# The causal mask of a two-stage attention kernel: added by VectorE in its pass over the scores instead of by a matrix product

## The chip, the cores and the metric

One Trainium2 chip, one core. The metric is the device time of one launch in microseconds (us). Engines: PE is TensorE's product stream and PEld its weight loads, DVE is VectorE, ACT ScalarE, POOL GpSimd, SP the engine whose queue issues all DMAs here.

## The reference, cut to what matters

Input x is [2, 1024, 512], in fp32. It is normalised over its last dimension; from it an attention block (16 heads of 128, 4 key and value heads, layer norm with gain and bias and rotary embedding on q and k, causal softmax, output projection) and a gated feed-forward net of width 1408 with integer weights are computed, and x + attention x silu(feed-forward) is returned.

```python
q = _layernorm(q, qn_g, qn_b); k = _layernorm(k, kn_g, kn_b)
q = q * cos + _rotate_half(q) * sin; k = k * cos + _rotate_half(k) * sin
scores = jnp.einsum('bhqd,bhkd->bhqk', q, k) / jnp.sqrt(jnp.float32(D))
causal = jnp.triu(jnp.ones((s, s), dtype=bool), k=1)
scores = jnp.where(causal, -jnp.inf, scores)
weights = jax.nn.softmax(scores, axis=-1)
attn = jnp.einsum('bhqk,bhkd->bhqd', weights, v)
```

## The kernel before, in words

Every fp32 operand of a product is split into a high and a low part, and each product is made as three (high x high, high x low, low x high).

`ffn_block` is the first stage, up to about 360 us: it normalises x, computes the feed-forward net and leaves the gate, the turned x and the turned attention weights in HBM. The change does not touch it.

`attention_block` is the second stage. It makes B x HKV = 8 passes, one for each batch and key head (`it`). A pass has eight tiles of 128 positions (n) and eight units (u): head h = u mod 4, half = u div 4 of the query positions; a unit has four tiles (t) of 128 query rows. A query tile sees `cols(t, u)` = (4 half + t + 1) x 128 keys, 128 to 1024. The steps of a pass, by the names that the orders use:

- `qkv n`: products of x tile n with the weights of the pass into a slot of `s_ps` (L1192, L1193); ACT copies v and the heads (L1025, L1028), DVE takes the low part of v (L1080).
- `stats`, `nbias`, `norm`, `scale`, `shift`, `rope`: layer norm and rotary embedding of the five heads of tile n on DVE, POOL and ACT; `scale` uses `rows`, the gains, which DVE multiplies once by D^-0.5 for q (L1071).
- `turn n`: five transposes into a slot (L1200), split by ACT and DVE into `q`, `k_low`, `k_high` (L1041, L1042, L1125, L1126).
- `S u.t`: scores of one query tile into a slot of `s_ps`. Per part (512 keys) three products over `c1` columns (L1212); `cols` is rounded up to a multiple of 256, so t = 2 has 512 columns in its last part for 384 seen ones, and t = 0 has 256 for 128. A fourth product in the last part, identity x `maskb` in bf16 over 128 columns (L1215), adds -3e38 above the diagonal. DVE finds the negated maximum of each row, `nmax` (L1130); ACT writes exp(s + nmax) to `pbuf` with its row sum in `lsum` (L1050). `pbuf` has two buffers, taken by u mod 2; ACT waits, at t = 0, until the transposes of unit u - 2 have read it (`pt_turned`).
- `T u.j`: transposes of the weights for key block j, up to four of 128x128 (L1228; an unseen block takes `zeros`); ACT copies (L1057), DVE takes the low part (L1136), into a ring of three `pT`. `T u.0` waits for the unit's last exponential.
- `PV u.j`: three products with v into `a_ps` (L1239).
- `sums u` (POOL) inverts `lsum`; `row u` and `spread u` (SP) send it through HBM to every partition as `lb`; `a u` multiplies it in: DVE (L1143), ACT (L1065), POOL (L1012).
- `out i`: 12 products with the output weights into `y_ps` (L1254), added up on DVE; the fourth pass of a batch finishes and stores.

S, qkv and turn share the two slots of `s_ps` in PE's order (`slot_of`, `held_by`). `wait_for_slot` makes PE wait for what ends the use two before: for an S that is `exp_done`, for qkv `vlo_done`, for turn `qklo_done`.

The order of the work is written out by hand for each engine: `PE_ORDER`, `ACT_ORDER`, `DVE_ORDER`, `POOL_ORDER`, `SP_ORDER`. Each is the list of steps of one pass, walked once per pass; ">" behind a step means that of the next pass (">>" the one after), "<" that of the pass before. Each engine works through its list strictly in order and waits on semaphores.

The constants (`ident`, `identb`, `maskb`, `zeros`) are made on POOL at the start of the stage, while the first weights are loaded.

```python
wide = -(-cols(t, u) // 256) * 256
for part in range(half + 1):
    c1 = min(wide - part * HALF * P, HALF * P)
```

## Time and profile before

| | us |
|---|---|
| three runs, median (lowest to highest) | 1526.86 (1524.73 to 1530.43) |
| the profiled execution: its time | 1526.21 |
| the profiled execution: span, first to last instruction | 1524.4 |
| PE busy (share of the span) | 1400.0 (92%) |
| DVE busy | 1050.0 (69%) |
| ACT busy | 779.7 (51%) |
| POOL busy | 550.7 (36%) |
| chain that ended last: PE's share | 67% |

The profile is of one execution. Its time is 1.8 us more than its span, the work around the first and the last instruction. A busy time is the sum of an engine's instruction times without overlap; products are pipelined, so PE can be busy without being at its peak, and two starts tell more than one duration. The granted clock is TensorE's, as a share of 2.4 GHz. The chain that ended last is followed back from the last instruction, each time to what released it.

### The profile page before, as it was taken

The numbers are of one execution on the slowest core, as the hardware profiler recorded it, in microseconds if no ns is written. First come the engines' busy times: TensorE is split into PE (matmuls) and PEld (weight loads), VectorE is DVE, ScalarE is ACT, GpSimd is POOL, SyncE is SP. The second block draws the span as 40 slices with busy tenths as digits, with TensorE's granted clock in tenths as the row PEclk, the third lists the DMA queues.
The fourth block names the chain that finished last, engine by engine and source line by source line (L and its number), as shares of the span: only waits on it lengthen the run. The fifth ranks groups of instructions, "written<-read, shape, count | busy, mean of one in ns | idle before, by whom it ended". The sixth has DMA issues, their size and how long they took to land.

```text
span 1524.4 us, 22098 instructions
## 1 busy us (share of the span) xinstructions
PE 1400.0 (92%) x7650; PEld 1162.2 (76%) x7650; DVE 1050.0 (69%) x2364; ACT 779.7 (51%) x1732; POOL 550.7 (36%) x607
## 2 busy tenths in 40 slices
PE   4886898992689999999999999999999999999896
PEld 3665787882567888888888888888888888888785
DVE  5664444441658867876877779798778778887865
ACT  2321333341356656665566565656656565665552
POOL 1111222221535335434443543444354345435311
PEclk9998999997799999999999999999999999999998
DMA  5223555665135115313510533272053025311322
GB/s 155 80 83 112 174 206 205 221 219 182 56 90 143 46 54 140 92 42 94 136 56 29 152 132 105 77 200 84 29 139 112 28 63 153 90 30 42 94 87 83
DMA packets 118603, 164.33 MB, mean 108 GB/s; under 512 B 18656, under 2 KB 68320, under 8 KB 117984
## 3 DMA queue, kind: packets, MB, share of 16 engines
q1 hardware_dynamic: 118496, 162.96, 35.2%
q8 instruction: 60, 0.98, 0.3%
q14 instruction: 47, 0.39, 0.1%
HBM read 125.05 MB, written 37.88 MB: 107 GB/s over the span
## 4 chain that ended last, share of the span: by engine, by line
PE 67%; DVE 4%; ACT 1%; issue 1%; POOL 1%; SPq 1%; DMA 0%; POOLq 0%; DVEq 0%; ACTq 0%
PE s_ps L1212 15%; PE a_ps L1239 13%; PE y_ps L1254 12%; PE s_ps L1192 11%; PE t_ps L1228 8%; PE s_ps L1193 6%; PE s_ps L1200 2%; PE s_ps L1215 1%; DVE q L1125 1%; SPq L914 1%; DVE lb L1143 1%; ACT pbuf L1050 1%; DVE pT L1136 0%; DMA wT<-wqkvT_scratch 0%; DVE nmax L1130 0%
## 5 line engine op out<-in xcount | busy, mean ns | idle before, releaser
L1192 PE MATMUL s_ps<-wT,xt 128*128 128x512 f32 x768 | 275.6, 401 | 25.8 <-DMA wT<-wqkvT_scratch 25.8
L1057 ACT CAST pT<-t_ps 128x512 fp32r<-128x512 f32 (+2 forms) x384 | 188.1, 501 | 177.7 <-PE t_ps L1228 175.3
L1050 ACT ACTIVATE pbuf<-s_ps,nmax 128x256 f32<-128x256 f32 (+7 forms) x256 | 190.2, 745 | 116.9 <-DVE nmax L1130 114.2
L1130 DVE TENSOR_REDUCE nmax<-s_ps 128x1 f32<-128x256 f32 (+7 forms) x256 | 192.1, 753 | 73.4 <-PE s_ps L1215 71.8
L1136 DVE TENSOR_TENSOR pT<-t_ps,pT 128x512 fp32r<-128x512 f32 (+2 forms) x384 | 216.2, 574 | 38.1 <-ACT pT L1057 38.0
L1212 PE MATMUL s_ps<-k_low,q 128*128 128x512 f32 (+1 forms) x768 | 209.5, 384 | 13.2 <-DVE k_low L1126 9.7
L1193 PE MATMUL s_ps<-wT,xt 128*128 128x256 f32 x768 | 215.2, 280 | 0.0
L1239 PE MATMUL a_ps<-pT,v_low 128*128 128x512 f32 (+2 forms) x768 | 207.0, 381 | 5.8 <-DVE lb L1143 3.3
L1254 PE MATMUL y_ps<-woT,aT 128*128 128x512 f32 x768 | 194.2, 402 | 6.4 <-POOL aT L1012 4.0
L1192 PEld LDWEIGHTS s_ps<-wT,xt 128*128 128x128 f32 x768 | 145.3, 189 | 58.0 <-issue 26.2
L1228 PE MATMUL t_ps<-ident,pbuf 128*128 128x128 f32 x1152 | 183.0, 274 | 3.0 <-DVE pT L1136 1.6
L1012 POOL TENSOR_TENSOR aT<-lb,aT 128x512 fp32r<-128x512 f32 x64 | 100.4, 1570 | 212.4 <-ACT aT L1065 212.4
L1254 PEld LDWEIGHTS y_ps<-woT,aT 128*128 128x128 f32 x768 | 141.8, 191 | 36.2 <-DVE yacc L1154 4.3
L1212 PEld LDWEIGHTS s_ps<-k_low,q 128*128 128x128 f32 x768 | 127.8, 192 | 32.7 <-DVE k_low L1126 13.3
L1228 PEld LDWEIGHTS t_ps<-ident,pbuf 128*128 128x128 f32 x1152 | 135.3, 141 | 22.8 <-ACT pbuf L1050 4.0
L1193 PEld LDWEIGHTS s_ps<-wT,xt 128*128 128x128 f32 x768 | 146.1, 190 | 0.0
L257 POOL TENSOR_TENSOR hT<-hf,hT 128x512 fp32r<-128x512 f32 x44 | 56.8, 1291 | 229.3 <-ACT hT L424 229.3
L1239 PEld LDWEIGHTS a_ps<-pT,v_low 128*128 128x128 f32 x768 | 123.8, 191 | 19.8 <-DVE lb L1143 5.5
L1035 ACT ACTIVATE heads<-heads,nbias,rstd 128x128 f32<-128x128 f32 x320 | 130.3, 489 | 7.2 <-DVE nbias L1100 7.2
L998 POOL TENSOR_TENSOR rotated<-heads,sin_sb 128x320 f32<-128x320 f32 x128 | 110.3, 883 | 57.9 <-DVE heads L1119 54.8
L577 PE MATMUL gu<-xT,wgT 128*128 128x512 f32 (+1 forms) x396 | 107.1, 418 | 18.8 <-DVE wuT L477 8.8
L1006 POOL TENSOR_TENSOR linv<-lsum,minus_one 128x4 f32<-128x4 f32 x64 | 67.4, 1054 | 138.5 <-ACT pbuf L1050 138.4
(106 smaller groups left out, 2273.4 us busy)
## 6 DMA issues: line engine op xcount, KB each, us to landing
xt<-xT_scratch SPq DMA_DIRECT2D x64, 512.0 KB, 4.2
wT<-wqkvT_scratch SPq DMA_DIRECT2D x48, 512.0 KB, 6.6
lb<-l_scratch SPq DMA_DIRECT2D x64, 256.0 KB, 3.9
woT<-woT_scratch SPq DMA_DIRECT2D x32, 512.0 KB, 5.5
wqkvT_scratch<-stage SPq DMA_DIRECT2D x24, 512.0 KB, 2.9
xT_scratch<-xT SPq DMA_DIRECT2D x4, 2048.0 KB, 7.1
woT_scratch<-stage SPq DMA_DIRECT2D x16, 512.0 KB, 2.9
raw<-in_wqkv SPq DMA_DIRECT2D x24, 256.0 KB, 3.4
```

Of the source, the lines that this page charges most:

```text
L998: last = pool.tensor_tensor(r[:, :, s, :], y[:, :, 1 - s, :], sine, ALU.mult)
L1035: last = act.activation(y, y, ACT.Identity, bias=nbias[:, n % 2, h:h + 1], scale=rstd[:, n % 2, h:h + 1])
L1050: act.activation(weights(u, t, 0, cols(t, u)), s_ps[:, slot, 0:cols(t, u)], ACT.Exp, bias=nmax[:, u % 2, t:t + 1], scale=1.0, accum_out=ls ...
L1057: act.copy(pT[:, k % PT_RING, 0, c:], t_ps[:, k % 2, c:]).then_inc(pthi_done, 1)
L1130: dve.tensor_reduce(nmax[:, u % 2, t:t + 1], s_ps[:, slot, 0:cols(t, u)], AX_X, ALU.max, negate=True).then_inc(max_done, 1)
L1136: dve.tensor_tensor(pT[:, k % PT_RING, 1, c:], t_ps[:, k % 2, c:], pT[:, k % PT_RING, 0, c:], ALU.subtract).then_inc(ptlo_done, 1)
L1192: pe.matmul(s_ps[:, slot, 0:REP * D], lhs, wT[:, wp, c, 0:REP * D], start=first, stop=final)
L1193: last = pe.matmul(s_ps[:, slot, REP * D:KV_COLS], lhs, wT[:, wp, c, REP * D:], start=first, stop=final)
L1212: last = pe.matmul(s_ps[:, slot, part * 512:part * 512 + c1], q[:, qp, h, i * P:(i + 1) * P], keys, start=n == 0, stop=n == 2 and part != ...
L1228: last = pe.transpose(t_ps[:, k % 2, t * P:(t + 1) * P], src, ident[:, :])
L1239: last = pe.matmul(a_ps[:, c:], v_place(it, j, vp), pT[:, k % PT_RING, pp, c:], start=j == 0 and n == 0, stop=j == blocks_of(u) - 1 and n ...
L1254: last = pe.matmul(y_ps[:, :], aT[:, ap, h, t * P:(t + 1) * P], woT[:, wp, h, :], start=h == 0 and ap == wp == 0, stop=h == REP - 1 and ap ...
```

## The change

The mask is no longer a product. DVE's pass over the scores now reads them together with a mask operand `hide` (bf16, 896 columns of 0 and then the 128x128 triangle of 3e38; a tile takes its last `cols` columns), writes the sum to `pbuf`, and keeps the minimum of each row in `least`. For that q is scaled by -D^-0.5, so the scores come negated, and a hidden one is large. ACT's exponential reads `pbuf` in place, with scale -1 and bias `least`. The slot is given back when DVE is done (`least_done`); the wait for `pt_turned` moves from ACT to DVE. S products with 384 columns in their last part (t = 2) are made at 384 columns. `identb`, `maskb` and the buffer of `zeros` go; `zeros` is a view of `hide`. All five orders are new. In the diff the lines of the orders are cut to some of those that changed.

```diff
@@ -651,7 +651,7 @@
 HALF = NST // 2
 HEAD_RING = 4
 PT_RING = 3
-MASKED = -3.0e38
+HIDDEN = 3.0e38
 
 
 def blocks_of(u):
@@ -677,49 +677,49 @@
 PE_ORDER = order("""
-T0.0 S1.2 T0.1 PV7.7< qkv4 qkv5 S1.3 PV0.0 T0.2 qkv6 S2.0 PV0.1 T0.3 T1.0 qkv7 PV0.2 PV0.3 T1.1 S2.1 out4< S2.2
...
-PV6.3 S0.0> T6.6 PV6.4 T6.7 PV6.5 T7.0 S0.1> turn2> PV6.6 T7.1 PV6.7 T7.2 turn3> PV7.0 T7.3 PV7.1 S0.2> T7.4
-PV7.2 S0.3> T7.5 PV7.3 PV7.4 T7.6 T7.7 PV7.5 S1.0> S1.1> PV7.6
+T0.0 T0.1 PV7.7< S1.1 qkv6 S1.2 PV0.0 T0.2 T0.3 S1.3 qkv7 PV0.1 S2.0 PV0.2 T1.0 T1.1 S2.1 S2.2 PV0.3 out4< S2.3
+PV1.0 S3.0 PV1.1 turn4 T1.2 T1.3 out5< S3.1 S3.2 T2.0 PV1.2 S3.3 out6< PV1.3 T2.1 turn5 T2.2 turn6 out7< qkv0>
+PV2.0 S4.0 PV2.1 T2.3 turn7 T3.0 PV2.2 S4.1 PV2.3 S4.2 T3.1 T3.2 S4.3 qkv1> S5.0 PV3.0 PV3.1 T3.3 T4.0 qkv2>
+PV3.2 PV3.3 T4.1 T4.2 S5.1 PV4.0 PV4.1 T4.3 T4.4 S5.2 qkv3> PV4.2 PV4.3 PV4.4 T4.5 T4.6 S5.3 PV4.5 T4.7 S6.0
...
+PV5.4 T5.6 T5.7 PV5.5 S7.0 S7.1 PV5.6 T6.0 T6.1 PV5.7 out3 T6.2 PV6.0 PV6.1 S7.2 turn2> T6.3 T6.4 PV6.2 S7.3
+T6.5 PV6.3 T6.6 S0.0> PV6.4 PV6.5 T6.7 T7.0 PV6.6 S0.1> PV6.7 T7.1 T7.2 turn3> PV7.0 PV7.1 T7.3 PV7.2 S0.2> T7.4
+T7.5 S0.3> PV7.3 PV7.4 T7.6 T7.7 qkv4> qkv5> PV7.5 PV7.6 S1.0>
 """)
 ACT_ORDER = order("""
...
+T3.2 S4.3 qkv1> norm0> T3.3 T4.0 a2 qkv2> T4.1 S5.0 T4.2 T4.3 T4.4 a3 qkv3> T4.5 norm1> S5.1 T4.6 S5.2 S5.3 T4.7
...
+T7.7 a6 qkv4> S0.3>
 """)
 DVE_ORDER = order("""
-nbias5 S2.0 qkv6 stats6 scale5 T0.3 rope4 nbias6 S2.1 a0 qkv7 T1.0 out4< stats7 S2.2 S2.3 T1.1 scale6 out5<
...
-T7.1 turn2> turn3> T7.2 S0.2> T7.3 T7.4 S0.3> T7.5 T7.6 S1.0> T7.7 S1.1> a7 S1.2> T0.0> out3 T0.1> stats4> qkv4>
...
+S1.2 qkv6 stats6 S1.3 scale5 T0.2 rope4 nbias6 T0.3 S2.0 qkv7 stats7 T1.0 S2.1 T1.1 a0 S2.2 out4< S2.3 scale6
...
+qkv0> S4.0 T2.3 turn7 T3.0 S4.1 S4.2 stats0> a2 S4.3 T3.1 nbias0> qkv1> T3.2 out7< S5.0 T3.3 T4.0 stats1>
+scale0> a3 T4.1 qkv2> T4.2 S5.1 stats2> T4.3 T4.4 rope0> S5.2 nbias1> stats3> T4.5 qkv3> nbias2> S5.3 T4.6 S6.0
...
+S0.0> a6 T7.1 S0.1> T7.2 turn3> T7.3 T7.4 T7.5 S0.2> S0.3> out3 T7.6 stats4> qkv4> T7.7 nbias4> S1.0> qkv5>
+stats5> T0.0> a7 S1.1> T0.1> scale4> nbias5>
 """)
 POOL_ORDER = order("""
-stats6 sums1 shift5 stats7 shift6 sums2 shift7 a0 a1 sums3 stats0> stats1> sums4 shift0> a2 a3 stats2> shift1>
...
+a7< shift5 stats7 sums1 shift6 sums2 shift7 a0 sums3 a1 stats0> sums4 shift0> stats1> a2 stats2> a3 stats3>
...
 """)
 SP_ORDER = order("""
-w3> load6< w4> row1 w5> spread1 row2 x1> x2> wo0 store5< spread2 row3 load7< spread3 store6< wo1 load0 x3>
...
-spread7 row0> x6> spread0> store3 x7> load5 x0>> w0>> w1>> w2>> store4
+w5> spread1 x1> store5< row2 wo0 x2> spread2 row3 load7< spread3 store6< wo1 wo2 x3> store7< wo3 load0 row4
...
+load5 row0> x7> spread0> x0>> w0>> w1>> w2>> row1> store4 w3>> load6 w4>>
 """)
@@ -756,9 +756,7 @@
         rotated = sb("rotated", [P, QK_COLS])
         xg = sb("xg", [P, 2, 2, DIM])
         ident = sb("ident2", [P, P])
-        identb = sb("identb", [P, P], BF16)
-        maskb = sb("maskb", [P, P], BF16)
-        zeros = sb("zeros", [P, P])
+        hide = sb("hide", [P, NST * P], BF16)
         lb = sb("lb", [P, 2, QT * P])
         stats = sb("stats2", [P, 2, HEADS, 6])
         moments = sb("moments2", [P, 2, HEADS, 2])
@@ -769,10 +767,11 @@
         minus_one = sb("minus_one", [P, 1])
         eps_col = sb("eps_col2", [P, 1])
         touched = sb("touched2", [P, 1])
-        nmax = sb("nmax", [P, 2, QT])
+        least = sb("least", [P, 2, QT])
         lsum = sb("lsum", [P, 2, QT])
         linv = sb("linv", [P, 2, QT])
         mask = pbuf[:, 1, 0:P]
+        zeros = hide[:, 0:2 * P].bitcast(F32)
 
         s_ps = ctx.enter_context(nc.psum_tensor("s_ps", [P, 2, S], F32))
         t_ps = ctx.enter_context(nc.psum_tensor("t_ps", [P, 2, QT * P], F32))
@@ -805,7 +804,7 @@
         qkhi_done = sem("qkhi_done")
         qklo_done = sem("qklo_done")
         s_done = sem("s_done")
-        max_done = sem("max_done")
+        least_done = sem("least_done")
         exp_done = sem("exp_done")
         linv_done = sem("linv_done")
         l_out = sem("l_out")
@@ -954,7 +953,7 @@
         def _(pool):
             pool.memset(ident[:, :], 0.0).then_inc(consts_made, 1)
             pool.memset(mask, 0.0).then_inc(consts_made, 1)
-            pool.memset(zeros[:, :], 0.0).then_inc(consts_made, 1)
+            pool.memset(hide[:, 0:(NST - 1) * P], 0.0).then_inc(consts_made, 1)
             pool.memset(minus_half[:, :], -0.5).then_inc(consts_made, 1)
             pool.memset(minus_one[:, :], -1.0).then_inc(consts_made, 1)
             pool.memset(eps_col[:, :], EPS).then_inc(consts_made, 1)
@@ -962,11 +961,10 @@
             pool.affine_select(out=ident[:, :], in_=ident[:, :], compare_op=ALU.not_equal, fill=1.0,
                                base=0, pattern=[[-1, P]], channel_multiplier=1).then_inc(consts_made, 1)
 
-            pool.affine_select(out=mask, in_=mask, compare_op=ALU.is_ge, fill=MASKED,
+            pool.affine_select(out=mask, in_=mask, compare_op=ALU.is_ge, fill=HIDDEN,
                                base=0, pattern=[[-1, P]], channel_multiplier=1).then_inc(consts_made, 1)
             pool.wait_ge(consts_made, 8)
-            pool.tensor_copy(identb[:, :], ident[:, :]).then_inc(consts_ready, 1)
-            pool.tensor_copy(maskb[:, :], mask).then_inc(consts_ready, 1)
+            pool.tensor_copy(hide[:, (NST - 1) * P:], mask).then_inc(consts_ready, 1)
             pool.wait_ge(rows_ready, 2)
 
             for it, kind, a in walk(POOL_ORDER):
@@ -1013,7 +1011,6 @@
 
         @block.scalar
         def _(act):
-            act.wait_ge(consts_ready, 2)
             for it, kind, a in walk(ACT_ORDER):
                 slot = slot_of.get((it, kind, a))
                 if kind == "qkv":
@@ -1045,10 +1042,9 @@
                     n = unit_count(it, u)
                     if t == 0 and n >= 2:
                         act.wait_ge(linv_done, n - 1)
-                        act.wait_ge(pt_turned, last_block(it, u - 2) + 1 if u >= 2 else last_block(it - 1, UNITS + u - 2) + 1)
-                    act.wait_ge(max_done, s_count(it, u, t) + 1)
-                    act.activation(weights(u, t, 0, cols(t, u)), s_ps[:, slot, 0:cols(t, u)], ACT.Exp,
-                                   bias=nmax[:, u % 2, t:t + 1], scale=1.0,
+                    act.wait_ge(least_done, s_count(it, u, t) + 1)
+                    act.activation(weights(u, t, 0, cols(t, u)), weights(u, t, 0, cols(t, u)), ACT.Exp,
+                                   bias=least[:, u % 2, t:t + 1], scale=-1.0,
                                    accum_out=lsum[:, u % 2, t:t + 1]).then_inc(exp_done, 1)
                 if kind == "T":
                     u, j = a
@@ -1066,9 +1062,10 @@
 
         @block.vector
         def _(dve):
+            dve.wait_ge(consts_ready, 1)
             dve.wait_ge(tables_in, 96)
             for part in range(2):
-                dve.tensor_scalar(rows[:, part, 0, :], rows[:, part, 0, :], D ** -0.5, None,
+                dve.tensor_scalar(rows[:, part, 0, :], rows[:, part, 0, :], -D ** -0.5, None,
                                   ALU.mult).then_inc(rows_ready, 1)
 
             for it, kind, a in walk(DVE_ORDER):
@@ -1126,9 +1123,13 @@
                     dve.tensor_tensor(k_place(it, n, 1), src[:, REP, :], k_place(it, n, 0), ALU.subtract).then_inc(qklo_done, 1)
                 if kind == "S":
                     u, t = a
+                    n = unit_count(it, u)
+                    if t == 0 and n >= 2:
+                        dve.wait_ge(pt_turned, last_block(it, u - 2) + 1 if u >= 2 else last_block(it - 1, UNITS + u - 2) + 1)
                     dve.wait_ge(s_done, s_count(it, u, t) + 1)
-                    dve.tensor_reduce(nmax[:, u % 2, t:t + 1], s_ps[:, slot, 0:cols(t, u)], AX_X, ALU.max,
-                                      negate=True).then_inc(max_done, 1)
+                    dve.tensor_tensor_reduce(weights(u, t, 0, cols(t, u)), s_ps[:, slot, 0:cols(t, u)],
+                                             hide[:, NST * P - cols(t, u):], 1.0, HIDDEN, ALU.add, ALU.min,
+                                             accum_out=least[:, u % 2, t:t + 1]).then_inc(least_done, 1)
                 if kind == "T":
                     u, j = a
                     k, c = block_count(it, u, j), first_col(u, j)
@@ -1161,7 +1162,7 @@
 
         @block.tensor
         def _(pe):
-            pe.wait_ge(consts_ready, 2)
+            pe.wait_ge(consts_ready, 1)
 
             def wait_for_slot(use):
 
@@ -1169,7 +1170,7 @@
                     return
                 it, kind, a = held_by[use]
                 if kind == "S":
-                    pe.wait_ge(exp_done, s_count(it, *a) + 1)
+                    pe.wait_ge(least_done, s_count(it, *a) + 1)
                 if kind == "qkv":
                     pe.wait_ge(vlo_done, tile_count(it, *a) + 1)
                 if kind == "turn":
@@ -1204,16 +1205,13 @@
                     h, half, i = u % REP, u // REP, QT * (u // REP) + t
                     if h == 0 and t % 2 == 0:
                         pe.wait_ge(qklo_done, tile_count(it, HALF * half + t + 1) + 1)
-                    wide = -(-cols(t, u) // 256) * 256
+                    wide = cols(t, u) if cols(t, u) % 512 == 384 else -(-cols(t, u) // 256) * 256
                     for part in range(half + 1):
                         c1 = min(wide - part * HALF * P, HALF * P)
                         for n, (qp, kp) in enumerate(((0, 0), (0, 1), (1, 0))):
                             keys = k_high[:, kp, 0:c1] if part else k_low[:, it % 2, kp, 0:c1]
                             last = pe.matmul(s_ps[:, slot, part * 512:part * 512 + c1], q[:, qp, h, i * P:(i + 1) * P], keys,
-                                             start=n == 0, stop=n == 2 and part != half)
-                        if part == half:
-                            last = pe.matmul(s_ps[:, slot, i * P:(i + 1) * P], identb[:, :], maskb[:, :],
-                                             start=False, stop=True)
+                                             start=n == 0, stop=n == 2)
                     last.then_inc(s_done, 1)
                 if kind == "T":
                     u, j = a
@@ -1224,7 +1222,7 @@
                         pe.wait_ge(ptlo_done, k - 1)
                     for t in range(first_col(u, j) // P, QT):
                         seen = j <= QT * (u // REP) + t
-                        src = weights(u, t, j * P, (j + 1) * P) if seen else zeros[:, :]
+                        src = weights(u, t, j * P, (j + 1) * P) if seen else zeros
                         last = pe.transpose(t_ps[:, k % 2, t * P:(t + 1) * P], src, ident[:, :])
                     last.then_inc(pt_turned, 1)
                 if kind == "PV":
```

## Rows read from the trace of the kernel before

**Rows 1.** The page: engine busy times; weight loads (KB, us to landing).

```profile
PE 1400.0 (92%) x7650; PEld 1162.2 (76%) x7650; DVE 1050.0 (69%) x2364; ACT 779.7 (51%) x1732; POOL 550.7 (36%) x607
...
wT<-wqkvT_scratch SPq DMA_DIRECT2D x48, 512.0 KB, 6.6
```

**Rows 2.** The table by stretches, of one plain pass.

```profile
core 0: us, PE busy (x) PEld busy (x) DVE busy (x) ACT busy (x) POOL busy (x), PEclk, DMA share, GB/s
...
719.18:854.98 135.80, 135.21 (x802) 114.19 (x801) 104.92 (x256) 82.48 (x193) 59.29 (x65) 1.00 0.30 86
```

**Rows 3.** What PE waited for in the six passes from 583.04 (us in total, times, longest).

```profile
PE a_ps L1239 <- DVE lb L1143: 1.8, 6, 0.3
```

**Rows 4.** PE's timeline, mask products and what follows (start us, us, what).

```profile
727.99 0.23 PE L1215 MATMUL s_ps<-maskb,identb 128*128 128x128 bf16 x1
728.05 0.28 PE L1228 MATMUL t_ps<-ident,zeros 128*128 128x128 f32 x1
...
738.38 0.23 PE L1215 MATMUL s_ps<-maskb,identb 128*128 128x128 bf16 x1
738.42 0.47 PE L1192 MATMUL s_ps<-wT,xt 128*128 128x512 f32 x1
738.73 0.28 PE L1193 MATMUL s_ps<-wT,xt 128*128 128x256 f32 x1
```

**Rows 5.** PE's timeline, triples of 512 and of 384 columns.

```profile
726.40 0.85 PE L1239 MATMUL a_ps<-pT,v_low 128*128 128x512 f32 x3
727.08 0.71 PE L1200 MATMUL s_ps<-ident,heads 128*128 128x128 f32 x5
...
731.04 0.69 PE L1239 MATMUL a_ps<-pT,v_low 128*128 128x384 f32 x3
731.56 0.53 PE L1212 MATMUL s_ps<-k_low,q 128*128 128x256 f32 x3
```

**Rows 6.** DVE's groups by shape, six passes (busy us, mean ns, idle before).

```profile
L1136 DVE TENSOR_TENSOR pT<-t_ps,pT 128x512 fp32r<-128x512 f32 x144 | 96.2, 686 | 8.4 <-ACT pT L1057 8.4
...
L1130 DVE TENSOR_REDUCE nmax<-s_ps 128x1 f32<-128x1024 f32 x24 | 29.4, 1226 | 16.1 <-PE s_ps L1215 16.1
...
L1130 DVE TENSOR_REDUCE nmax<-s_ps 128x1 f32<-128x512 f32 x24 | 16.3, 680 | 5.3 <-PE s_ps L1215 5.3
...
L1090 DVE COPY touched<-stats 128x1 f32<-128x1 f32 x48 | 7.4, 154 | 1.7
```

**Rows 7.** ACT's groups by shape in the first stage, 0 to 370 us.

```profile
L403 ACT CAST wuT<-raw 128x512 fp32r<-128x512 f32 x11 | 6.8, 615 | 0.0
...
L403 ACT CAST xT<-prep 128x512 fp32r<-128x512 f32 x6 | 3.5, 585 | 18.0 <-PE prep L558 18.0
```

**Rows 8.** ACT's groups by shape, six passes.

```profile
L1035 ACT ACTIVATE heads<-heads,nbias,rstd 128x128 f32<-128x128 f32 x241 | 98.3, 490 | 0.4 <-DVE nbias L1100 0.4
...
L1050 ACT ACTIVATION_READ_ACCUMULATOR pbuf<-s_ps,nmax 128x1 f32 x192 | 38.0, 198 | 0.0
...
L1050 ACT ACTIVATE pbuf<-s_ps,nmax 128x128 f32<-128x128 f32 x24 | 9.0, 374 | 8.0 <-DVE nmax L1130 8.0
```

**Rows 9.** PE's timeline in the ramp of the second stage [idle before].

```profile
419.94 1.33 PE L1200 MATMUL s_ps<-ident,heads 128*128 128x128 f32 x5 [0.78 <-ACT pbuf L1050]
...
428.00 0.62 PE L1212 MATMUL s_ps<-k_low,q 128*128 128x256 f32 x3 [0.92 <-ACT pbuf L1050]
```

**Rows 10.** PE's timeline, the end of a pass.

```profile
822.38 0.96 PE L1239 MATMUL a_ps<-pT,v_low 128*128 128x512 f32 x3 [0.30 <-DVE lb L1143]
...
824.63 0.93 PE L1212 MATMUL s_ps<-k_low,q 128*128 128x512 f32 x3 [0.16 <-DVE k_low L1126]
```

**Rows 11.** SP's timeline around the weight loads of the next pass.

```profile
853.55 6.52 SPq L914 DMA_DIRECT2D wT<-wqkvT_scratch  x5
...
861.87 0.54 SPq L914 DMA_DIRECT2D wT<-wqkvT_scratch  x1
```

**Rows 12.** POOL's timeline, power of tile 7's statistics.

```profile
860.38 1.18 POOL L982 TENSOR_TENSOR rstd<-veps,minus_half 128x5 f32<-128x5 f32 x1
```

29 lines of the change are left out of this document (10 added, 19 removed).

## The prediction

> **What bounds the kernel now.** I read the page's busy shares first: PE is busy 92% of the span, DVE 69%, ACT 51% [rows 1]. Shares are an average over stages, so next the table by stretches. From 447 us on the kernel repeats one pass over a head group every 135.8 us, eight passes in all; in a plain pass PE is busy 135.2 of 135.8 us at the full granted clock (1.00, the 2.4 GHz level), DVE 104.9, ACT 82.5 [rows 2]. A busy PE can still stand behind its own pipeline, so third PE's list of waits over six passes: the longest item is 1.8 us in total, and none of its items is the scores' slot or an exponential [rows 3]. TensorE's instruction stream is the bound; what leaves it shortens the pass, eight times over, unless another engine becomes late. About 0.5% either way (7.6 us) is what a measurement of this kernel can tell from no change.
>
> **Removed from PE: the mask product**, one for each of 8 units x 4 tiles, 32 a pass. Its price is what it adds between the starts of its neighbours. Before another full-rate product: the mask starts at 738.38, the next product at 738.42 (0.04 us), and the interval after that one is 738.73 - 738.42 = 0.31 [rows 4] where an undisturbed triple of 512 columns takes 0.68 / 3 = 0.23 each (726.40 to 727.08) [rows 5]: 0.04 + 0.08 = 0.12 us. Before a transpose: 727.99 to 728.05, 0.06 us [rows 4]. Counted over the PE timeline of the pass from 719.18 there are 18 masks of the first kind and 14 of the second: 18 x 0.12 + 14 x 0.06 = 3.0 us a pass. The Trainium skill (TensorE: Matmul & The Clock Gate, section Back-to-back issue gap) gives about 81 ns for a 128-column product in a stream of weight loads and products; 32 of them would be 2.6 us a pass, an estimate that would put the end 3 us later than the sum below. No row here has that figure; the two pairs of starts show 0.12 and 0.06, and those I take.
>
> **Removed from PE: 128 of 512 columns** in three products of each S tile with t = 2, 8 tiles a pass. A PV triple takes 0.68 us at 512 columns and 0.52 at 384 (731.04 to 731.56) [rows 5]: 0.16 x 8 = 1.3 us a pass. If the shorter product did not cover its weight load the saving would be nil; the 384-column pair shows that it does.
>
> Together 4.3 us a pass, 34.4 us over eight.
>
> **Added on DVE.** The scores pass becomes one that adds a second operand, writes the scores to SBUF and keeps the minimum. At 512 columns the reduction takes 680 ns, and a subtraction that also reads PSUM and SBUF and writes SBUF takes 686 [rows 6]. So the streams themselves cost nothing to speak of. Whether the minimum comes out in an instruction of its own no DVE row shows; ACT's accumulating pass has one of 198 ns [rows 8], and the nearest one-element DVE operation takes 154 [rows 6]. Lower bound 0, or a little below if the reduction's tail goes; upper bound 0.20 us; I take 0.15, as DVE's own row is the nearest. The Trainium skill (VectorE: DVE Perf Modes, section Two Vector instructions with no wait between them) says that an operation which also writes out its accumulator is two instructions, which would agree with the 0.15. Times 32 that is 4.9 us a pass (0 to 6.4): DVE 104.9 to 109.8 of about 131.3. It is covered by DVE's 30.9 idle us a pass; without that cover it would be 39 us over eight passes, the whole gain.
>
> **Changed on ACT.** The exponential reads SBUF instead of PSUM. Casts of 128x512 take 585 ns from PSUM and 615 from SBUF [rows 7]; a 128-column pass with scale and bias from SBUF takes 490 against 374 for the exponential from PSUM [rows 8]. So 0.03 to 0.12 us more each, 1 to 4 us a pass, under 53 idle us of ACT; below nothing by no row. Nearest is the cast, the same kind of data: 0.03.
>
> **Waits that move.** The wait for the transposes of two units back (the weights' buffer) goes from ACT to DVE, ahead of the first tile of a unit. Behind it on DVE stand, by the new order, T2.3 and turn7 (at S4.0) or T3.3 and T4.0 (at S5.0). In the new PE order T2.3 follows S4.0 by one product group, T3.3 follows S5.0 by two, so DVE stands 0.7 to 1.5 us there (a group is 0.5 to 0.7 us [rows 5]). Who waits for that is PV2.3 and PV4.0, each several groups further on; I cost it at nothing, covered by those, and at 1.5 us twice a pass, 24 us in all, if they were not there. The scores' slot is given back after DVE, no longer after ACT: in the plain passes PE shows no wait on it [rows 3], but in the ramp it does twice, 0.78 and 0.92 us [rows 9]: -1.7 us.
>
> **Moved steps.** PE: with a6 on DVE, PV7.0 now has T7.1, T7.2 and turn3 between it and PV6.7 where it had T7.2 and turn3, and S0.2 has PV7.2 more in front of it. Today these two are where PE stands idle in a pass: 0.30 us for DVE's lb and 0.16 for k_low [rows 10]. An added PV alone is 0.5 to 0.7 us, so both could go: 0.46 x 8 = 3.7 us. Against it stands a longer DVE pass in the same chain; I book half, -2 us. qkv4 and qkv5 of the next pass move ahead of S1.0: the same work on PE, and their copies on ACT and DVE come ahead of S0.3's exponential and S1.0, whose results are not wanted before both products (8 us) are through: nothing.
> SP: row1 moves ahead of w3 to w5, and on POOL sums1 moves behind stats7. Today five weight loads go out from 853.55 to 860.07 and the sixth at 861.87 [rows 11]. Afterwards row1 waits for sums1 and so for DVE's statistics of tile 7. At today's times these are through POOL's power at 860.38 + 1.18 = 861.6 [rows 12]; one more such operation for sums1 makes 862.7, three loads at 6.52 / 5 = 1.3 us each 866.6, and 6.6 us to landing [rows 1] 873.2. The next pass's qkv0 starts at 738.42 + 135.8 = 874.2 [rows 4, 2]. One us of cover at today's times; the new DVE order has stats7 before T1.0 and out4 (2.8 us of products) instead of behind them, so some 4 us. Nothing; without cover, 1 to 2 us a pass. Of the other SP moves, x2 now stands behind wo0, which waits for out7; out7 comes before qkv0 on PE and x2 is wanted two tiles later: nothing.
> Constants: one POOL copy less and a longer zero fill, before the first weights have landed: nothing.
>
> **Sum.** On the profiled execution (span 1524.4, its time 1526.2; the median of three is 1526.9, 0.7 higher): 1526.2 - 34.4 - 1.7 - 2 = 1488.
>
> **Rivals.**
> 1. Stalls grow. From S to exponential it gets 0.18 to 0.32 us longer (DVE 0.15 to 0.20, ACT 0.03 to 0.12). A unit's first transpose waits for its last exponential, 8 units a pass. If all eight expose 0.3 us: 2.4 x 8 = 19 us, and no stall removed: 1526.2 - 34.4 + 19 = 1511. For it: DVE's busy share rises from 77 to 84%. Against: no such wait shows today, and slots come earlier.
> 2. All stalls go and the ramp gains more, as qkv4 fills it: 1488 - 2 for the other half and up to 10 for the 1.2 us or so of small waits and late starts a pass: 1476. For it: the two places of [rows 10]; against: one order has to serve PE and DVE.
> 3. DVE becomes the bound (the other side). If the new pass runs at half rate, each column costs another (1226 - 680) / 512 = 1.07 ns [rows 6]; with 576 columns on average 0.61 us, 19.7 us a pass: DVE 104.9 + 19.7 + 4.9 = 129.5. If half of its idle time stays, 15 us, a pass takes 144.5, 8.7 more than today: 1526.2 + 70 = 1596. It decides from an added 0.5 us per tile on: 104.9 + 15 + 32 x 0.5 = 136. Against: the 686 ns row runs two streams at full rate. The Trainium skill (Vector Engine (DVE) Microarchitecture Reference, section Points that are easy to get wrong) names a halved rate for an accumulating operation with two SBUF sources that are not bf16; here one source is in PSUM and the other is bf16, so by that wording it would not apply.
> 4. The change does not do what it says on PE: the mask product was covered by weight loads, and only the columns and the small terms gain: 1526.2 - 1.3 x 8 - 3.7 = 1512. Against: the starts in [rows 4].
>
> **How the numbers follow.** Forecast 0.53 (1481 to 1496), rival 1 0.23 (up to 1511), rival 2 0.13, rival 3 0.05, rival 4 0.03, 0.03 for something else that is slower or the same. The range 1474 to 1510 holds the forecast, rival 2 and nearly all of rival 1. Faster by over 0.5% (below 1519): 0.53 + 0.23 + 0.13 + 0.03 = 0.92, less a little for waits of the new orders that no row shows: 0.90. Within 0.5%: 0.04. Slower: rival 3 and a part of the rest: 0.06.
>
> **What would show it.** Right: a plain pass of 131 to 132 us, PE still busy nearly all of it, no mask product, S triples of 0.52 us, the new DVE pass at 512 columns between 0.68 and 0.9 us including what reads its minimum, exponentials 0.03 to 0.12 longer, PV7.0 and S0.2 without their stall. Wrong: a new DVE pass of over 1.2 us on average, PE waits on ACT's exponential or on DVE of over 2 us a pass, PE waits on the weights' DMA at qkv0, or S triples that did not get shorter.

## The result, and the profile after

| | before | after |
|---|---|---|
| median of four runs each (lowest to highest), us | 1525.8 (1521.1 to 1530.4) | 1490.7 (1488.9 to 1495.1) |
| the profiled execution: time | 1526.21 | 1495.07 |
| PE busy | 1400.0 | 1363.3 |
| DVE busy | 1050.0 | 1053.1 |

The ratio is 0.9773, 95% interval 0.9751 to 0.9794: faster by 2.3%. The forecast was 1488 (1474 to 1510). The profiled execution of the changed kernel is the slowest of its four, so it gained 31.1 us where the medians gained 35.1; the sums below are made on the profiled ones.

First, where the time went. Cut at the first product of the second stage and at the first product of each `out0`, the two traces give these stretches:

| us | before | after | difference |
|---|---|---|---|
| ramp: first qkv0 to first out0 | 129.56 | 133.37 | +3.8 |
| six times from out0 to the next out0 (a plain one; the one that finishes a batch) | 817.6 (135.8; 138.0) | 791.7 (131.3 to 131.7; 134.3) | -25.9 |
| from out0 to out0 of the last pass | 126.34 | 117.13 | -9.2 |
| from the last out0 to the end | 70.84 | 71.08 | +0.2 |

Every plain pass gives 4.3 us; the last one gives twice that; the ramp takes some back. The page and the table by stretches of the changed kernel, the latter for a plain pass and for the last one (columns as in [rows 2]):

```profile
PE 1363.3 (91%) x7394; PEld 1162.4 (78%) x7394; DVE 1053.1 (71%) x2620; ACT 777.9 (52%) x1732; POOL 559.4 (37%) x606
```

```profile
645.00:776.42 131.42, 130.88 (x770) 114.41 (x769) 106.20 (x289) 82.43 (x193) 60.52 (x64) 1.00 0.31 89
...
1305.06:1422.19 117.13, 114.83 (x674) 99.66 (x673) 95.92 (x233) 77.11 (x179) 51.50 (x53) 1.00 0.21 64
```

PE has 32 instructions fewer in a pass (802 in [rows 2], 770 here) and is still busy all but 0.54 us of it. DVE has one more for each of the 32 score tiles and is busy only 1.3 us longer (106.20 against 104.92). The groups by shape, over 560 to 1370 us, show why (busy us, mean ns, idle before):

```profile
L1130 DVE CUSTOM_DVE_ANT_0 pbuf<-s_ps,hide 128x1024 f32<-128x1024 f32 x24 | 29.3, 1221 | 2.0 <-PE s_ps L1213 1.6
...
L1130 DVE CUSTOM_DVE_ANT_0 pbuf<-s_ps,hide 128x512 f32<-128x512 f32 x25 | 16.9, 677 | 0.0
L1130 DVE DVE_READ_ACCUMULATOR2_ANT least<- 128x1 f32 x196 | 16.4, 84 | 0.2
...
L1046 ACT ACTIVATE pbuf<-pbuf,least 128x512 f32<-128x512 f32 x25 | 18.6, 744 | 0.0
...
L1046 ACT ACTIVATE pbuf<-pbuf,least 128x128 f32<-128x128 f32 x25 | 10.1, 404 | 0.0
```

The new pass costs what the plain reduction cost: 677 ns against 680, 1221 against 1226 [rows 6], although it reads a second operand and writes the whole tile. The minimum comes out in an instruction of its own, 84 ns. But these 84 ns are not added to the pass: the reading starts 0.07 us before the pass ends, and the next instruction starts together with it. DVE's timeline of the changed kernel (start us, us, what):

```profile
984.17 0.68 DVE L1130 CUSTOM_DVE_ANT_0 pbuf<-s_ps,hide 128x512 f32<-128x512 f32 x1
984.78 0.08 DVE L1130 DVE_READ_ACCUMULATOR2_ANT least<- 128x1 f32 x1
984.78 0.69 DVE L1103 TENSOR_TENSOR heads<-heads,rows 128x512 f32<-128x512 f32 x1
```

Where the next DVE work follows at once, it starts 607 ns after a pass over 512 columns, in the median over the six passes, and it started 599 ns after the plain reduction; at 1024 columns 1143 and 1141. The exponential from SBUF takes 404 ns for 128 columns, where it took 374 from PSUM [rows 8].

What PE waited for over the same stretch (us in total, times, longest):

```profile
PE s_ps L1201 <- DVE heads L1116: 2.2, 6, 0.4
PE s_ps L1213 <- DVE least L1130: 1.6, 2, 1.3
PE s_ps L1213 <- DVE k_high L1123: 1.1, 6, 0.2
PE s_ps L1201 <- DVE least L1130: 0.6, 1, 0.6
```

Both waits of [rows 10] are gone, the one for `lb` ahead of PV7.0 and the one for `k_low` ahead of S0.2. In their place `turn2` waits 0.35 us a pass for DVE's rope (`heads`), and S3.2, the score tile behind `out5` and S3.1, waits 0.18 us for `k_high`: it takes the slot of `s_ps` that `turn4` had, and that comes free when DVE has the low part of that tile's k. The two `least` items all lie in the one pass that finishes a batch. PE's timeline of the plain pass has just these two waits:

```profile
674.60 0.74 PE L1201 MATMUL s_ps<-ident,heads 128*128 128x128 f32 x5 [0.35 <-DVE heads L1116]
...
722.02 3.01 PE L1252 MATMUL y_ps<-woT,aT 128*128 128x512 f32 x12
724.87 0.52 PE L1213 MATMUL s_ps<-k_low,q 128*128 128x256 f32 x3
725.57 0.80 PE L1213 MATMUL s_ps<-k_low,q 128*128 128x384 f32 x3 [0.18 <-DVE k_high L1123]
```

No item of the list is a DMA or an exponential.

The ramp is where it got worse. PE's timeline there, of the changed kernel (column as in [rows 9]):

```profile
412.03 1.30 PE L1201 MATMUL s_ps<-ident,heads 128*128 128x128 f32 x5 [10.77 <-DVE heads L1116]
418.86 1.30 PE L1201 MATMUL s_ps<-ident,heads 128*128 128x128 f32 x5 [5.52 <-DVE heads L1116]
419.81 0.99 PE L1213 MATMUL s_ps<-k_low,q 128*128 128x256 f32 x3
```

and of the kernel before:

```profile
407.83 1.30 PE L1200 MATMUL s_ps<-ident,heads 128*128 128x128 f32 x5 [6.04 <-DVE heads L1119]
415.86 0.98 PE L1212 MATMUL s_ps<-k_low,q 128*128 128x256 f32 x3 [6.72 <-DVE k_low L1126]
```

Both enter the stage at 380.0 us. The second `turn` runs 4.2 us later than before, then a third one is waited for ahead of S0.0, which starts 4.0 us later. No product waits for an exponential there any more, but the waits for a slot are not gone with it: `turn3`, the first of the two in [rows 9], now waits 0.87 us for DVE's pass, S2.3 0.93 and S3.1 2.47. PE's waits for `least` from 376 to 512 us:

```profile
PE s_ps L1213 <- DVE least L1130: 3.4, 2, 2.5
...
PE s_ps L1201 <- DVE least L1130: 0.9, 1, 0.9
```

### The profile page after: what moved, and what is told of

It reads as the page before. It is cut to its first block, busy times and chain, and to the rows that moved or that the text cites. A ratio compares the mean times of both kernels' runs of the same rounds, so it can differ in the third digit from the quotient of the medians.

```text
span 1493.3 us, 21903 instructions
## 1 busy us (share of the span) xinstructions
PE 1363.3 (91%) x7394; PEld 1162.4 (78%) x7394; DVE 1053.1 (71%) x2620; ACT 777.9 (52%) x1732; POOL 559.4 (37%) x606
## 4 chain that ended last, share of the span: by engine, by line
PE 61%; DVE 10%; issue 1%; ACT 1%; SPq 1%; DMA 1%; POOL 0%; POOLq 0%; DVEq 0%
PE s_ps L1213 12%; PE a_ps L1237 12%; PE s_ps L1193 12%; PE y_ps L1252 9%; PE t_ps L1226 8%; PE s_ps L1194 6%; PE s_ps L1201 2%; DVE heads L1116 1%; DVE pbuf L1130 1%; DVE heads L1110 1%; DVE pT L1137 1%; DVE heads L1115 1%; DVE lb L1144 1%; SPq L913 1%; DVE q L1122 1%
## 5 line engine op out<-in xcount | busy, mean ns | idle before, releaser
L1053 ACT CAST pT<-t_ps 128x512 fp32r<-128x512 f32 (+2 forms) x384 | 181.4, 499 | 171.2 <-PE t_ps L1226 168.4
L1130 DVE CUSTOM_DVE_ANT_0 pbuf<-s_ps,hide 128x256 f32<-128x256 f32 (+7 forms) x256 | 191.2, 752 | 44.0 <-PE s_ps L1213 32.4
L1046 ACT ACTIVATE pbuf<-pbuf,least 128x256 f32<-128x256 f32 (+7 forms) x256 | 199.5, 782 | 28.1 <-DVE least L1130 27.1
L1213 PE MATMUL s_ps<-k_low,q 128*128 128x512 f32 (+2 forms) x768 | 202.3, 374 | 9.5 <-DVE least L1130 5.0
L1237 PE MATMUL a_ps<-pT,v_low 128*128 128x512 f32 (+2 forms) x768 | 188.4, 367 | 1.4 <-DVE lb L1144 0.9
L1226 PE MATMUL t_ps<-ident,pbuf 128*128 128x128 f32 x1152 | 170.7, 273 | 0.4 <-DVE pT L1137 0.3
L1213 PEld LDWEIGHTS s_ps<-k_low,q 128*128 128x128 f32 x768 | 126.9, 192 | 26.6 <-DVE least L1130 7.1
L1237 PEld LDWEIGHTS a_ps<-pT,v_low 128*128 128x128 f32 x768 | 128.2, 189 | 19.5 <-DVE lb L1144 2.7
L987 POOL TENSOR_TENSOR heads<-heads,rows 128x512 f32<-128x512 f32 x64 | 88.9, 1389 | 134.0 <-DVE heads L1104 134.0
```

The source lines that it names most:

```text
L1046: act.activation(weights(u, t, 0, cols(t, u)), weights(u, t, 0, cols(t, u)), ACT.Exp, bias=least[:, u % 2, t:t + 1], scale=-1.0, accum_out ...
L1053: act.copy(pT[:, k % PT_RING, 0, c:], t_ps[:, k % 2, c:]).then_inc(pthi_done, 1)
L1130: dve.tensor_tensor_reduce(weights(u, t, 0, cols(t, u)), s_ps[:, slot, 0:cols(t, u)], hide[:, NST * P - cols(t, u):], 1.0, HIDDEN, ALU.add ...
L1213: last = pe.matmul(s_ps[:, slot, part * 512:part * 512 + c1], q[:, qp, h, i * P:(i + 1) * P], keys, start=n == 0, stop=n == 2)
L1226: last = pe.transpose(t_ps[:, k % 2, t * P:(t + 1) * P], src, ident[:, :])
L1237: last = pe.matmul(a_ps[:, c:], v_place(it, j, vp), pT[:, k % PT_RING, pp, c:], start=j == 0 and n == 0, stop=j == blocks_of(u) - 1 and n ...
```

## The experiments

Twelve kernels were run. Three price the parts of the change, two load DVE, one puts the slot's return back, and six are about the ramp.

**The columns.** e1_wide is the changed kernel with S rounded up to 256 columns again.

```diff
-wide = cols(t, u) if cols(t, u) % 512 == 384 else -(-cols(t, u) // 256) * 256
+wide = -(-cols(t, u) // 256) * 256
```

> The changed kernel, but the S products with t = 2 are made at 512 and 1024 columns again. My theory (PE's stream sets the time and a product costs its columns): 1.3 us a pass, 10 us over eight, so 1501 where the changed kernel is 1491. Rival (a 384-column product is held by its weight load, or PE has slack): no difference, 1491. If the columns cost more than the PV triple showed: over 1504.

Measured: 1500.2 (1497.3 to 1502.3), ratio 0.9828 [0.9805, 0.9851], a plain pass of 132.3 to 132.5 us. The columns are worth 0.95 us a pass, not the 1.3 of the forecast. The price of one product was right: over two plain passes of each kernel the median distance from start to start of a score product is 232 ns at 512 columns and 175 at 384, so 24 x 0.057 = 1.36 us. Followed step by step against e1, seven of the eight tiles with t = 2 are 0.16 to 0.18 us shorter. The eighth, S7.2, gives nothing: `turn2` right behind it now waits 0.35 us for DVE's rope, in e1 0.20. Another 0.2 us come back spread over S3.3, PV1.2 and the qkv steps and were not followed. S3.2's wait is no part of the loss; e1 has it too (0.17 us).

**The mask product.** e2_zero_product is the changed kernel with one product of 128 zero columns behind each score tile, as the mask product stood there.

```diff
-                         start=n == 0, stop=n == 2)
+                         start=n == 0, stop=n == 2 and part != half)
+    if part == half:
+        last = pe.matmul(s_ps[:, slot, i * P:(i + 1) * P], hide[:, 0:P], hide[:, 0:P],
+                         start=False, stop=True)
```

> The changed kernel with a fourth product put back in every S tile, a bf16 product of zeros over 128 columns in the place of the mask product; nothing else. My theory: 3.0 us a pass (18 x 0.12 + 14 x 0.06), 24 us over eight, 1515. By 81 ns for each: 21 us, 1512. Rival (the product was covered by weight loads): under 5 us, below 1496.

Measured: 1516.2 (1514.1 to 1519.2), ratio 0.9935 [0.9915, 0.9956], a plain pass of 134.4 to 134.6 us. So 32 products cost 3.0 us a pass, 95 ns each, over the same six passes; 3.0 was worked out from [rows 4]. The Trainium skill's 81 ns (TensorE: Matmul & The Clock Gate, section Back-to-back issue gap) would be 2.6: here the trace of before was the better guide, and the measurement decides for it. Rival 4 is out.

**The orders.** e3_old_orders has all of the new operations and the kernel before's five orders.

```diff
-PE_ORDER, ACT_ORDER, DVE_ORDER, POOL_ORDER, SP_ORDER of the changed kernel
+PE_ORDER, ACT_ORDER, DVE_ORDER, POOL_ORDER, SP_ORDER of the kernel before
```

> The changed operations in the five orders of the kernel before. My theory (what leaves PE's stream is nearly the whole gain; the new orders are worth some 4 us, of which the ramp is now known to go the other way): 1490 to 1505. Rival (the gain needs the new orders, as DVE now waits for the transposes at S2.0, S3.0, S6.0 and S0.0 in places the old order did not foresee): over 1510.

Measured: 1498.0 (1497.4 to 1500.2), ratio 0.9811 [0.9786, 0.9836]. By stretches:

| us | ramp | plain pass | last pass |
|---|---|---|---|
| before | 129.6 | 135.8 | 126.3 |
| new operations, old orders (e3) | 127.6 | 132.7 | 123.6 |
| changed kernel | 133.4 | 131.5 | 117.1 |

In the old orders the new operations give 3.1 us a pass, not the 3.0 + 0.95 that e2 and e1 show for them in the new ones; there some 0.9 us is lost again. The new orders give 1.2 us a pass and 6.5 in the last pass, and cost 5.8 in the ramp.

**The slot's return.** e9_old_orders_slot is e3 with the slot given back behind the exponential, as before.

```diff
-pe.wait_ge(least_done, s_count(it, *a) + 1)
+pe.wait_ge(exp_done, s_count(it, *a) + 1)
```

> e3_old_orders (the new operations in the kernel before's orders) with the scores' slot given back behind the exponential, as in the kernel before, instead of behind the DVE pass. Theory: in the plain passes no scores product waits for its slot, so they stay at 132.7 us; in the ramp the two waits of 0.78 and 0.92 us come back: about 2 us more than e3_old_orders' 1498.0, so 1500. Rival (the early return also feeds the plain passes): a pass of 133.5 us or more, an end above 1504.

Measured: 1504.9 (1497.9 to 1507.4), ratio 0.9862 [0.9836, 0.9887]. In the trace the ramp is 129.4 us, 1.8 more than e3's (1.7 was forecast from [rows 9]), and a plain pass 132.9 to 133.0, 0.2 more. That is 1.8 + 8 x 0.2 = 3.4 us. But of the ramp's 1.8 only 0.5 is idle time of PE (22.8 us in e3, 23.4 in e9); the other 1.3 is busy time, with the granted clock at 0.89 and 0.88 in the mean. The waits for a slot do come back: in e9 `turn3` waits 0.78 us, S1.1 0.51 and `turn4` 0.87, in e3 0.68, 0.15 and 0.14; other waits are shorter in e9. The medians, against their own runs of the kernel before, lie some 8 us apart; the six runs of e9 spread over 9.5 us, so what is beyond the 3.4 stays open. The new orders leave no place for the old return: there ACT's `turn3` of the next pass stands ahead of S0.0's exponential, and the chain would close on itself.

**DVE's cover.** e7_dve_short and e8_dve_long add one DVE reduction of constants behind each new pass, 2 and 384 columns wide; its result is not used.

```diff
+dve.tensor_reduce(spare[:, m % 4:m % 4 + 1], cos_sb[:, 0, 0:2], AX_X, ALU.max)        # e7
+dve.tensor_reduce(spare[:, m % 4:m % 4 + 1], cos_sb[:, 0:6, :], AxisListType.XY, ALU.max)  # e8
```

> The changed kernel with one more tiny DVE reduction (128x2) behind each new scores pass, 32 a pass, some 0.1 us each, 3 us of DVE a pass (25 us over eight). Theory (DVE's idle time hides it, the pass stays on TensorE): within 3 us of the changed kernel's 1491. Rival (DVE's chain from scores to exponential is already exposed at most tiles, so that each 0.1 us shows): up to 25 us more, 1505 to 1516.

> The changed kernel with one more DVE reduction over 384 columns behind each new scores pass, some 0.5 us each, 32 a pass: DVE's busy time in a plain pass goes from 106 to some 123 of 131.5 us. Theory in the prediction's own terms (half of DVE's idle time stays whatever is added, so that it becomes the bound from 0.5 us a tile on): a pass of 123 + 15 = 138 us, 6 to 7 us more, an end at 1540 to 1550. Rival (DVE can be filled to near its whole span before TensorE waits): 1491 to 1500.

Measured: e7 1492.8 (1490.1 to 1497.2), ratio 0.9791 [0.9767, 0.9816], a pass of 131.5 to 131.7. Its reduction takes 149 ns by its record, but the next instruction starts only 66 ns later than in the changed kernel (673 ns after the start of a 512-column pass against 607), and DVE's busy time in a plain pass goes from 106.2 to 107.9 us. These 32 x 66 ns = 2.1 us a pass cost nothing that can be measured. e8 1551.3 (1548.4 to 1552.4), ratio 1.0164 [1.0137, 1.019], slower than before. The group, the list of PE's waits (both over 560 to 1370 us) and a plain pass of e8:

```profile
L1138 DVE TENSOR_REDUCE spare<-cos_sb 128x1 f32<-128x384 f32 x186 | 101.8, 547 | 0.0
```

```profile
PE t_ps L1232 <- DVE pT L1143: 10.0, 7, 1.6
PE s_ps L1207 <- DVE heads L1118: 9.2, 5, 2.2
PE s_ps L1219 <- DVE k_high L1125: 3.8, 6, 0.6
PE s_ps L1219 <- DVE least L1132: 3.7, 7, 0.9
```

```profile
792.77:931.53 138.76, 133.19 (x771) 114.23 (x769) 123.12 (x321) 82.45 (x194) 61.56 (x64) 1.00 0.32 92
```

DVE's busy time grows by 123.12 - 106.20 = 16.9 us and the pass by 7.3, and DVE keeps 138.76 - 123.12 = 15.6 us idle: "half of its idle time stays, 15 us", as rival 3 put it. Its formula, busy time plus 15, gives 138.1 us for a measured pass of 138.8. Its deciding point, 0.5 us a tile on top of the kernel before's 104.9, lies between the two runs, which do not narrow it further: (107.9 - 104.9) / 32 = 0.09 us costs nothing, (123.1 - 104.9) / 32 = 0.57 costs 61 us. DVE's list set the pass while DVE was 89% busy. (The median is just above the range expected.)

**The ramp.** All of the following walk the changed kernel's orders in the eight passes and another list only in the ramp, that is for the steps of the first pass that are done ahead of it. e5_ramp has the kernel before's list on all four engines, but for `qkv4` and `qkv5` ahead of `S1.0` and the steps behind it, which the changed passes need.

```diff
-for ahead, kind, a in table:
+for ahead, kind, a in RAMPS.get(id(table), table) if at == -1 else table:
```

> The changed kernel with the order of the kernel before in the ramp alone (the steps of the first pass that run ahead of it), all other orders as changed. Theory (the ramp is longer since norm1 on ACT now stands behind qkv3 and turn1 so comes 4.2 us later): 4 us less than the changed kernel, 1487. Rival (the ramp's length is set by POOL's and DVE's chain whatever ACT's order, or the time is lost later): no difference, 1491.

Measured: 1484.5 (1483.8 to 1488.7), ratio 0.9736 [0.9712, 0.9759]: the ramp is 126.1 us instead of 133.4, all later stretches are the changed kernel's within 0.3 us. (The first stage, which no edit touches, took 3.3 us less in this execution than in the changed kernel's.) Its median is 6.2 us below the changed kernel's and the two intervals just overlap, but the ramps tell them apart: with the changed list they were 133.4, 135.0 (e1), 133.3 (e2) and 132.2 us (e7), a scatter of some 1.5 us either way. This kernel beats the one before, and by its ramp the changed one.

Which step? e10_ramp_norm1 moves one step on ACT and one on POOL, e11_ramp_turns moves the `turn` steps, each alone:

```diff
e10  ACT   -qkv2> qkv3> norm1> norm2>               +qkv2> norm1> qkv3> norm2>
     POOL  -stats2> stats3> shift1>                 +stats2> shift1> stats3>
e11  PE    -turn1> turn2> S0.0> S0.1> turn3>        +turn1> S0.0> S0.1> turn2> turn3>
     ACT   -turn1> turn2> turn3> S0.0> S0.1>        +turn1> S0.0> S0.1> turn2> turn3>
     DVE   -turn2> rope3> S0.0> S0.1> turn3>        +S0.0> rope3> S0.1> turn2> turn3>
```

> The changed kernel with two steps swapped in the ramp alone: on ACT norm1 goes ahead of qkv3 again, on POOL shift1 ahead of stats3, as in the kernel before. Theory (these two set when turn1 can run on TensorE, 412.0 against 407.8 us in the trace, so 4 us of the ramp's 7.3): a ramp (first qkv0 to first out0) of 129 to 130 us where the changed kernel has 133.4, an end at 1487. Rival (turn2 and turn3 ahead of S0.0 and its exponential cost the whole 7.3): the ramp stays at 133, the end at 1491.

> The changed kernel with turn2 (TensorE, DVE) and turn2, turn3 (ACT) put behind S0.0 and S0.1 again in the ramp alone; norm1 and shift1 stay as changed. Theory (this is the smaller part, some 3 us of 7.3, because S0.0 and its exponential no longer wait for two more tiles' heads): a ramp of 130 to 131 us, an end at 1488. Rival (it is the whole): a ramp of 126 to 127 us, 1484. Second rival (norm1 alone set it): the ramp stays at 133.

Measured: e10 1491.8 (1491.2 to 1495.4), ratio 0.9781 [0.976, 0.9801], a ramp of 134.1 us, no better. e11 1489.2 (1487.3 to 1493.2), ratio 0.9761 [0.9738, 0.9784], a ramp of 129.6. So in these traces the `turn` steps ahead of S0.0 make 3.8 of the 7.3 us, and my first theory, `norm1`, fell: by itself it even made the second `turn` wait longer, since on DVE `nbias3`, which stands ahead of `rope1`, then waited 5.0 us for POOL. PE's wait for that turn in e10:

```profile
414.91 1.30 PE L1224 MATMUL s_ps<-ident,heads 128*128 128x128 f32 x5 [13.92 <-DVE heads L1139]
```

For the other 3.5 us, e12_ramp_dve adds the old lists of DVE and POOL to e11, and e13_ramp_norm1_dve adds the old place of `norm1` to that. What then differs from e5 is one step on ACT:

```diff
e12  DVE, POOL  lists of the kernel before (statistics, nbias, scale, rope)
e13  ACT   as e12, and  -qkv2> qkv3> norm1>         +qkv2> norm1> qkv3>
e5   ACT   as e13, and  -norm2> norm3> turn0> turn1>  +norm2> turn0> norm3> turn1>
```

> e11_ramp_turns with the kernel before's order of statistics, nbias, scale and rope on DVE and POOL in the ramp as well; on ACT norm1 stays behind qkv3, as changed. The ramp of e11_ramp_turns is 129.6 us, of e5_ramp 126.1. Theory (DVE's order, in which nbias3 stands ahead of rope1 and waits for POOL, is what is left): a ramp of 126 to 127 us, an end near 1485. Rival (norm1 behind qkv3 on ACT is needed as well): the ramp stays at 129 to 130 us, the end at 1489.

> e12_ramp_dve with norm1 ahead of qkv3 on ACT in the ramp; what then still differs from e5_ramp is norm3 ahead of turn0 on ACT. Theory (DVE's old order and norm1 ahead of qkv3 are worth something only together: norm1 gives what DVE's rope1 and then turn1 wait for): a ramp of 126 to 127 us, an end near 1485. Rival (norm3 ahead of turn0 and turn1 on ACT keeps the heads' copies, and with them S0.0, late): the ramp stays at 129 to 130 us, the end at 1489.

Measured: e12 1489.5 (1486.8 to 1493.1), ratio 0.9763 [0.9742, 0.9785], ramp 129.5; e13 1489.3 (1487.5 to 1492.6), ratio 0.9761 [0.9741, 0.9781], ramp 129.3. Neither DVE's list nor `norm1` gives anything that can be seen in the ramp's length; the step left is `norm3` ahead of `turn0` on ACT, and from e13 to e5 the ramp falls by 3.2 us. PE's timeline, second `turn` and S0.0, of e13 (stage begun at 378.56):

```profile
406.13 1.30 PE L1226 MATMUL s_ps<-ident,heads 128*128 128x128 f32 x5 [6.60 <-DVE heads L1141]
415.58 1.62 PE L1238 MATMUL s_ps<-k_low,q 128*128 128x256 f32 x6 [8.15 <-DVE k_low L1148]
```

and of e5 (stage begun at 376.69):

```profile
403.85 1.30 PE L1226 MATMUL s_ps<-ident,heads 128*128 128x128 f32 x5 [6.03 <-DVE heads L1141]
411.87 1.62 PE L1238 MATMUL s_ps<-k_low,q 128*128 128x256 f32 x6 [6.73 <-DVE k_low L1148]
```

In e13 the second `turn` comes 27.6 us into the stage, in e5 27.2, nearly the same; S0.0 comes at 37.0 against 35.2, because in e13 ACT waits 5.0 us for `nbias3` and normalises tile 3 (2.0 us) before it copies `turn0`, and the copies of `turn1`, DVE's `k_low` and S0.0 stand behind that; e5 copies `turn0` before that wait. By S1.0 the difference is 2.4 us.

How firm is this split? PE's work in these ramps is the same (572 to 574 products), so a ramp's length can be cut into PE's idle time, which the waits make, and its busy time, which for the same products changes with the granted clock (a mean here of stretches at its two levels, 1.2 and 2.4 GHz):

| ramp, us | length | PE idle | PE busy | granted clock |
|---|---|---|---|---|
| changed list (changed kernel; e1, e7) | 133.4; 135.0, 132.2 | 27.7; 27.2, 27.5 | 105.6; 107.8, 104.7 | 0.87; 0.86, 0.87 |
| e10 | 134.1 | 31.2 | 102.9 | 0.88 |
| e11 | 129.6 | 26.6 | 102.9 | 0.89 |
| e12 | 129.5 | 27.3 | 102.2 | 0.89 |
| e13 | 129.3 | 25.3 | 104.0 | 0.88 |
| e5 | 126.1 | 23.9 | 102.2 | 0.90 |

Of the 7.3 us between the changed list and e5's, 3.9 are idle time and 3.4 busy time at a lower clock. With the same list the idle time stays within 0.6 us while the length scatters by 2.8. Counted in idle time the `turn` steps give 1.1 us, DVE's and POOL's lists -0.7, `norm1` behind these 2.0 and `norm3` 1.5. So the list as a whole is shown to matter, and `norm3` gives something by either count; how the rest divides is not settled by one trace of each kernel, and the time intervals of e10 to e13 overlap with the changed kernel's.

e6_ramp_fill is e5 with `qkv4` and `qkv5` put in front of `turn1` and S0.0 in the ramp, where PE stands idle, and their copies moved with them on ACT and DVE.

```diff
-PE  qkv3> turn0> turn1> S0.0> S0.1> turn2> turn3> S0.2> S0.3> qkv4> qkv5> S1.0>
+PE  qkv3> turn0> qkv4> turn1> qkv5> S0.0> S0.1> turn2> turn3> S0.2> S0.3> S1.0>
```

> As e5_ramp (the kernel before's order of steps in the ramp), but the products qkv4 and qkv5 of the first pass are put between turn0, turn1 and S0.0 in the ramp, where TensorE stands idle, with their copies on ACT and DVE. Work of about 8 us leaves the stretch behind S0.3. Theory (the ramp is bound by the chain statistics, norm, rope, turn, and TensorE's idle time there is free): 4 to 7 us below e5_ramp's 1484.5, so 1478 to 1481. Rival (the copies of qkv4 and qkv5 stand ahead of rope and turn on DVE and ACT and lengthen that chain by as much): 1484 to 1488.

Measured: 1483.3 (1479.9 to 1486.0), ratio 0.9718 [0.9695, 0.974], a ramp of 125.4: 0.6 us shorter, which the runs do not tell from e5. The 4 to 7 us came, and did not stay. The table by stretches of e5, from the start of the ramp to S1.0 and from S1.0 to the first out0:

```profile
376.69:429.65 52.96, 36.19 (x177) 30.75 (x178) 28.87 (x100) 18.89 (x47) 22.41 (x26) 0.77 0.17 52
429.65:502.76 73.11, 66.03 (x400) 57.65 (x398) 61.81 (x192) 47.02 (x116) 39.83 (x44) 1.00 0.45 127
```

and of e6:

```profile
379.88:426.16 46.28, 35.43 (x176) 29.46 (x177) 25.75 (x88) 18.06 (x46) 21.25 (x24) 0.87 0.19 59
426.16:505.31 79.15, 71.43 (x399) 62.25 (x398) 63.60 (x204) 47.84 (x118) 41.13 (x45) 0.92 0.42 117
```

e6 is at S1.0 6.7 us earlier: the filling works. Then it needs 6.0 us more for the same work. Only 0.6 of these are idle time (7.7 against 7.1 us); 5.4 are busy time of PE, with a mean granted clock of 0.92 where e5 has 1.00. In one stretch of e6 the clock falls to 0.72 while PE stands idle for a part of it:

```profile
445.88:451.88 6.00, 3.78 (x21) 2.92 (x21) 5.97 (x13) 4.13 (x14) 4.11 (x5) 1.00 0.81 189
451.88:457.88 6.00, 4.43 (x21) 4.13 (x22) 4.87 (x15) 2.13 (x7) 3.29 (x4) 0.72 1.15 314
```

Why the clock falls in e6 there and not in e5, where PE idles about as much, stays open. This is one trace of each, and the profiled execution of e6 is the slowest of its five.

## Why the prediction was right, and where it was not

By its own steps:

- **PE's stream bounds the pass**: right. What left it shortened every pass; 131.5 us lies in the 131 to 132 that was to be seen.
- **Mask product, 3.0 us a pass**: right, 3.0 (e2).
- **Columns, 1.3 us a pass**: a mis-sized term, 0.95 (e1). The price of a product, 0.16 us for three, was about right (3 x 57 ns); but behind S7.2 `turn2` waits for DVE's rope and takes that tile's gain back, and 0.2 us more are lost elsewhere, which the step had not looked for. The two terms together were to give 34.4 us over eight passes; e1 and e2 give 8 x (3.0 + 0.95) = 31.6.
- **DVE's new pass, +0.15 us a tile, covered**: inside the stated bounds (0 to 0.20), but mis-sized. Reading the minimum is an instruction of its own, as supposed, but its 84 ns lie over the end of the pass and the start of the next work; DVE's busy time grew by 1.3 us a pass, 0.04 us a tile, and the second operand and the write added nothing. The step took an instruction's length for its cost. The Trainium skill's sentence on an accumulator output being two instructions (VectorE: DVE Perf Modes, section Two Vector instructions with no wait between them) agrees with the trace's 84 ns rows. The Trainium skill's halved rate for two SBUF sources that are not bf16 (Vector Engine (DVE) Microarchitecture Reference, section Points that are easy to get wrong) did not come up, 677 ns against 680. The cover is shown up to e7's 3.0 us over the kernel before (107.9 against 104.9), not for the 4.9 that were booked.
- **Exponential from SBUF, +0.03 to 0.12**: right, 404 - 374 = 0.03 at 128 columns, 0.04 in the mean of all shapes; under ACT's idle time.
- **The transposes' wait moved to DVE, nothing**: right. DVE waits for them 8.5 us in 560 to 1370 us, 1.4 a pass, and no PV waits for that.
- **Earlier slot, ramp -1.7**: right in part. e9 against e3 gives 1.8, but only 0.5 of that is idle time of PE, and ramps with one list differ by that much. The wait ahead of S1.1 went, from 0.92 to 0.15 us in e3; the one ahead of `turn3` stayed (0.78, in e3 0.68, in the changed kernel 0.87), now for DVE's pass. And it was booked alone, as if the ramp's order did not change.
- **Stalls at PV7.0 and S0.2, -2**: failed as a sum. Both went (0.30 and 0.16 us), as the moved steps were to do; but `turn2` now waits 0.35 us a pass for rope and S3.2 0.18 for its slot, so 0.53 came for 0.46. The step looked at the two places where PE stood idle, and not at where the new order would make it stand.
- **Moved steps, "nothing"**: the step that failed most. It was argued for the plain pass, where `qkv4` and `qkv5` and the rest do move under cover, and never for the ramp, where the same list is walked with nothing else to do: there it costs 7.3 us against the kernel before's list (e5), 3.9 of them as idle time of PE, with the `turn` steps ahead of S0.0 and `norm3` ahead of `turn0` as the steps found. Instead of -1.7 the ramp became 3.8 us longer. With the kernel before's list in the ramp it is 3.5 shorter than before, and the median 1484.5.
- **The last pass** was counted as one of eight. It gave 9.2 us, 4.9 more than a plain one. Of the 9.2, PE's busy time is 121.52 - 114.83 = 6.7 and its idle time 4.8 - 2.3 = 2.5; part of the busy time is the granted clock, 0.97 before and 1.00 after in this pass. e3 shows that the new orders do most of it (123.6 in the old ones): in the last pass no steps of a next one lie between, and the old orders then made PE wait for rope (2.0 us) and `pT` (1.4). That the orders matter where cover is gone is the same lesson as in the ramp, with the other sign. The table by stretches of the last pass before:

```profile
1327.21:1453.55 126.34, 121.52 (x705) 101.69 (x705) 96.66 (x211) 75.44 (x176) 50.24 (x53) 0.97 0.21 59
```

So on the profiled executions 38 us were forecast and 31 came. The six passes gave 25.9 against 6 x 4.55 = 27.3 (the 4.3 and the stalls' 0.25), 1.4 short. The last one gave 9.2 against 4.6, 4.6 too much. Ramp and tail, over which the eighth pass's 4.6 and the slot's 1.7 were to be spread, took 4.0 where they were to give 6.3: 10.3 short. The forecast was made for the profiled execution, and there it is 7 us off; the median is within 3 us of it (0.2%) because the profiled execution of the changed kernel is its slowest, and because the last two errors go against each other. That closeness is in part luck.

Of the rivals, the first (stalls grow) did not happen as told: no first transpose of a unit waits for its last exponential in a plain pass. The second's gain in the ramp from `qkv4` is not there: e6, which fills it, ends 0.6 us shorter than e5; and where its two stalls went, two others came. The third (DVE as the bound) did not happen, but e8 shows that its price was well made. The fourth is out by e2.

## What to carry to other kernels

When a list of steps written for the steady state is also walked at the start and at the end, cost a moved step in all three: where no other work lies between, each engine's order is on the path, and a list that lets the first unit's chain (norm, turn, copy, scores) go ahead of work for later tiles, as e5's does, was the shorter one here. When an idle engine is filled, check the time of the work behind it as well: in e6 PE was 6.7 us earlier at S1.0, and the same products behind it took 5.4 us longer at a lower granted clock. Where that clock changes, compare idle times and not only lengths. An engine with idle time can set the pass before it is full: here, with 16.9 us more put on it, 15.6 of 139 us stayed idle on DVE while PE waited for it. And what an instruction costs is the distance to the start of the next one, not its own length: 84 ns of reading the minimum came to at most 0.04 us a tile.

## What the runs showed of the hardware

A DVE pass over a PSUM tile that also adds an SBUF operand, writes the tile to SBUF and keeps the minimum takes as long as the plain maximum reduction did (752 ns in the mean of 256, where the page of before has 753). Reading the minimum is an instruction of 84 ns that overlaps with the pass and with the next work, which starts 607 ns after a 512-column pass against 599 after the reduction. So the mask and the row extreme in one pass moved 3.0 us of products a pass off the bound engine, for 1.3 us more of busy time on DVE. The reduction of only two columns in e7 takes 149 ns by its record and puts the next start 66 ns later.
